# Low rows waited for late, a gate in two steps, and an order drawn again for a four-stage attention and expert block

## The chip, the cores and the metric

The kernel runs on one core of one Trainium2 chip. The metric is device microseconds of one execution; lower is better. A core has TensorE (PE), VectorE (DVE), ScalarE (ACT), GpSimd (POOL) and a queue engine (SP) that issues most DMAs. Each engine runs its own instructions strictly in order and waits on semaphores.

## What is computed

The reference takes 1024 tokens of width 512, in 4 batches of 256, through four blocks, each added to its input:

```python
x = x + attn_a(layernorm(x), Wqkv, q_ln_w, q_ln_b, k_ln_w, k_ln_b, Wout)  # causal, ALiBi, 32 heads of 16
x = x + ffn(layernorm(x), W_base, b_base, W_gate, A, B)                   # base + 2 of 8 low-rank experts
x = x + attn_b(layernorm(x), Wq, bq, Wk, bk, Wv, bv, Wo, bo)              # attends within a sequence, causal
x = x + ffn(layernorm(x), W_base, b_base, W_gate, A, B)
```

In `ffn` a gate product gives 8 logits and the experts' 8 x 16 inner values; the two largest logits, softmaxed, weigh the inner values, which a second small product adds to the base product. All is float32.

## The kernel before

The work is cut into 8 stages `g`: stages 0 to 3 are the first attention and its feed-forward part on batches 0 to 3, stages 4 to 7 the second. A stage has two halves `t` of 128 tokens. What its names mean:

- `xt`: transposes of the normed input; ACT rounds them from `ps_tr` into a high part (`xt_high`), and DVE subtracts that for a low part (`xt_low`). `at_high`/`at_low` (attention output), `x2t_high`/`x2t_low` (input of the feed-forward part, in the same tiles `at_h`, `at_l`) and `hwt_high`/`hwt_low` (weighed inner values, `hw_h`, `hw_l`) are made in the same way.
- `qkv`, `wo`, `ffn`, `ffn_low`: products with 128 token rows and 512 columns. Each chunk `c` of the inner dimension takes three matmuls, in `passes`: high rows by high weights, high rows by low weights, low rows by high weights. A wide product is 4 such chunks, each a step of its own that others may stand between. `h` is the gate: per chunk a wide matmul (both weight parts, 272 columns, L812) and a narrow one with the low rows (L813).
- `s` (32 heads a stage): scores from which DVE takes row maxima (`s_max`, two tensor instructions a head); `peak_pieces`, `peak_turn`, `peak_rows` carry the maxima into rows of `qt` by a small DMA. `st` (16 pairs of heads) computes the scores again, transposed, with the peak subtracted; ACT's `exp`, POOL's `mask`, then `pv`, `o_copy`, `o_turn`, `o_norm`, 4 heads at a time.
- `expand`: 12 DMAs for each half of the heads that spread the pieces of q and k over `qt` and `kt`. They wait for the last `st` of that half of the stage before, since `qt` and `kt` exist once.

What stands where on each engine is decided by `order_of_work`, a planner that runs when the kernel is built: every step has an engine, an assumed length and what it comes after; each engine takes the ready step of the lowest rank; the rank is the path left to the end plus an offset of its kind from the table `SHIFT`. DMA transfers go through one engine of the planner called `moves`. The planner sets the order alone; real waits are the semaphores in the code.

Of the kernel before, what the change touches and what calls it, by code (L numbers as in the profile page):

```python
# [26 lines left out]
KC = D // P  # L27
H = 32
HD = D // H
SEQ = 256  # L30
NT = SEQ // P
# [26 lines left out]
PRODUCTS = ("qkv", "wo", "ffn", "ffn_low", "h")  # L58
# [3 lines left out]
SHIFT = dict(at=(-249.5, 0.47), at_high=(-254.3, 0.25), at_low=(-15.4, -0.16), exp=(-163.7, -1.57),  # L62
             expand=(183.3, 0), expand_k=(-250.2, 0), ffn=(11.5, 0), ffn_low=(-29.9, 4.98), ffn_out=(127.5, 0),
             h=(19.2, -0.91), h_out=(-10.1, 0), hwt=(-204.7, 0), hwt_high=(120.5, 0.7), hwt_low=(389, 1.34),
             land_expand=(-29.1, -0.93), land_expand_k=(39.1, 0), land_w_load=(-14.3, 2.46),
             land_x2_load=(79.9, -0.27), land_x_load=(41.9, -0.79), land_y_store=(-33.8, 0), lift=(-140.3, 1.62),
             ln1_norm=(283.2, -0.03), ln1_power=(274.6, 0.81), ln1_stats=(551.2, -0.23), ln2_norm=(-107.4, -0.93),
             ln2_power=(139.3, 0.11), ln2_stats=(-99.4, 0.02), mask=(-51.8, -1.8), o_copy=(15.3, 0.28),
             o_norm=(-10.5, 0.97), o_turn=(-199.5, 0), peak_copy=(595.1, 1.39), peak_pieces=(-54.4, -1.2),
             peak_rows=(-27.6, 0), peak_turn=(-113.8, 0.06), piece_high=(-267.5, -0.3), piece_low=(-163.5, -1.99),  # L70
             piece_mid=(203.4, -1.25), piece_rest=(-184.7, -0.39), pv=(9.1, 0.17), qk_norm=(238.4, 0),
             qk_power=(21.1, 0.69), qkv=(10.6, -0.55), qkv_out=(-10.4, -3.95), route_exp=(-279.5, -2.22),
             route_max=(-22.9, 0), route_rank=(-427.8, 1.18), route_weight=(-478.6, 0), s=(0.7, 0),
             s_max=(-482.3, -1.05), small_constants=(-332.7, -0.81), st=(-18.3, 0.09), turn=(-66.3, -0.65),
             w_high=(-349.8, -0.09), w_load=(-87.9, 0), w_low=(80.5, 0.43), w_low_pool=(57.7, 0), wo=(-20.1, 0.47),
# [10 lines left out]
def work():  # L86
# [32 lines left out]
    for g in range(STAGES):  # L119
# [5 lines left out]
        for t in range(NT):  # L125
# [7 lines left out]
            for n in range(3):  # L133
# [17 lines left out]
                for c in range(KC):  # L151
                    add("qkv", (g, t, n, c), "PE", 0.69 if g else 0.92, first if c == 0 else [("qkv", g, t, n, c - 1)],
                        take="products" if c == 0 else None)
# [1245 lines left out]
```

## Time and profile before

| | us |
|---|---|
| median of 3 runs (lowest, highest) | 519.67 (517.86, 520.49) |
| the profiled execution | 518.45 |
| its span in the trace | 516.5 |
| busy PE / DVE / POOL / ACT | 475.1 / 364.1 / 270.8 / 266.1 |

The profiled execution lies 1.22 us under the median, and 1.95 us of it lie outside the span. PE is by far the busiest engine.

### The profile page before, as it was taken

To read this page: it belongs to the slowest core of one execution; us is meant where nothing else is said; L and a number is where in the kernel's file an instruction comes from. 1 tells how busy PE (TensorE), PEld (TensorE's weight loads), DVE (VectorE), ACT (ScalarE), POOL (GpSimd) and SP (SyncE) were. 2 spreads that over 40 slices of the span, in tenths; PEclk is the share of its full clock that TensorE was granted. 3 is DMA by queue.
4 is the path that set the end of the run, shared out by engine and by line. 5 is a ranking of instruction groups with operands and counts; after the bars stand their busy time and mean duration, and the time that the engine had idled before them with its cause. 6 is when DMAs were issued, how large, how long until landed. Compare 5 with 4: busy or idle time off the path is not lost.

```text
span 516.5 us, 11408 instructions
## 1 busy us (share of the span) xinstructions
PE 475.1 (92%) x3784; PEld 346.9 (67%) x3784; DVE 364.1 (71%) x1553; ACT 266.1 (52%) x490; POOL 270.8 (52%) x513
## 2 busy tenths in 40 slices
PE   3999588889999999899999999999999999999876
PEld 1447354447767777678867777878687878776554
DVE  3655499276956989689948894769667874886234
ACT  5574367726763587554654565336533554255420
POOL 4596658525761585426832583556535652764230
PEclk9999798899999999999999999999999999999979
DMA  8929841440036301983055205321424041700001
GB/s 266 180 76 253 207 124 45 124 125 3 2 92 195 85 3 44 243 224 65 5 148 163 69 3 146 112 75 43 125 80 126 3 108 59 205 3 24 22 0 41
DMA packets 42850, 50.57 MB, mean 98 GB/s; under 512 B 6141, under 2 KB 31485, under 8 KB 42749
## 3 DMA queue, kind: packets, MB, share of 16 engines
q1 hardware_dynamic: 39432, 47.89, 33.6%
q10 hardware_dynamic: 3360, 1.97, 1.7%
q8 instruction: 30, 0.49, 0.4%
q14 instruction: 28, 0.22, 0.1%
HBM read 20.08 MB, written 4.19 MB: 47 GB/s over the span
## 4 chain that ended last, share of the span: by engine, by line
PE 62%; DVE 17%; POOL 6%; DMA 6%; issue 3%; ACT 3%; ACTq 1%; SPq 0%; POOLq 0%; DVEq 0%
PE ps_mm L656 11%; PE ps_mm L657 10%; PE ps_mm L658 10%; PE ps_pv L765 8%; DVE masked L1178 6%; PE ps_st L739 5%; PE ps_s L721 3%; PE ps_tr L663 3%; DMA xa<-x 2%; PE ps_s L720 2%; PE ps_st L741 2%; DMA kt<-pieces_t 2%; PE ps_pv L663 2%; DVE wq_l L1107 2%; PE ps_mm L812 1%
## 5 line engine op out<-in xcount | busy, mean ns | idle before, releaser
L1178 DVE CUSTOM_DVE_ANT_0 masked<-ps_s,cbf 128x128 f32<-128x128 f32 (+1 forms) x512 | 153.4, 352 | 23.2 <-PE ps_s L721 22.5
L955 ACT ACTIVATE pt<-ps_st 128x768 f32<-128x768 f32 x128 | 103.6, 810 | 69.3 <-PE ps_st L741 55.9
L1076 POOL TENSOR_SCALAR_AFFINE_SELECT pt<-pt 128x512 f32<-128x512 f32 x128 | 82.7, 649 | 100.7 <-ACT pt L955 100.5
L720 PE MATMUL ps_s<-kt,qt 109*128 109x128 bf16 x256 | 54.5, 226 | 11.0 <-DVE pm L1178 6.3
L721 PE MATMUL ps_s<-kt,qt 109*128 109x256 bf16 x256 | 63.7, 276 | 0.0
L765 PE MATMUL ps_pv<-pt,v 128*17 128x256 f32 (+1 forms) x1024 | 54.9, 333 | 5.2 <-DVE on L1195 3.3
L739 PE MATMUL ps_st<-qt,kt 112*128 112x256 bf16 x256 | 57.9, 280 | 1.7 <-ACT pt L955 1.4
L741 PE MATMUL ps_st<-qt,kt 112*128 112x128 bf16 x256 | 49.8, 221 | 0.0
L656 PE MATMUL ps_mm<-wq_h,xt_h 128*128 128x512 f32 x104 | 48.2, 463 | 0.0
L720 PEld LDWEIGHTS ps_s<-kt,qt 109*128 109x128 bf16 x256 | 24.7, 98 | 31.3 <-DVE pm L1178 18.4
L765 PEld LDWEIGHTS ps_pv<-pt,v 128*17 128x17 f32 x1024 | 24.1, 97 | 31.3 <-issue 13.0
L1178 DVE DVE_READ_ACCUMULATOR2_ANT pm<- 128x1 f32 x512 | 42.3, 83 | 0.0
L657 PE MATMUL ps_mm<-wq_l,xt_h 128*128 128x512 f32 x104 | 42.0, 403 | 0.0
L658 PE MATMUL ps_mm<-wq_h,xt_l 128*128 128x512 f32 x104 | 41.7, 401 | 0.0
L964 ACT ACTIVATE ot<-ps_pv 128x256 f32<-128x256 f32 x64 | 24.5, 383 | 31.9 <-PE ps_pv L765 31.3
L656 PE MATMUL ps_mm<-xt_h,wq_h 128*128 128x256 f32 x128 | 40.3, 315 | 0.0
L739 PEld LDWEIGHTS ps_st<-qt,kt 112*128 112x128 bf16 x256 | 25.0, 98 | 21.9 <-issue 14.1
L1190 DVE RECIPROCAL rc<-ps_pv 128x8 f32<-128x8 f32 x64 | 13.0, 204 | 37.0 <-PE ps_pv L663 36.9
L1051 POOL TENSOR_TENSOR pieces_t<-rest,pieces_t 128x512 bf16<-128x512 f32 x32 | 37.6, 1174 | 2.7
L657 PE MATMUL ps_mm<-xt_l,wq_h 128*128 128x256 f32 x128 | 36.0, 281 | 0.0
L658 PE MATMUL ps_mm<-xt_h,wq_l 128*128 128x256 f32 x128 | 35.9, 280 | 0.0
L1047 POOL CAST pieces_t<-rest 128x512 bf16<-128x512 f32 x32 | 20.3, 633 | 20.6 <-DVE rest L1160 18.1
(145 smaller groups left out, 1172.6 us busy)
## 6 DMA issues: line engine op xcount, KB each, us to landing
qt<-pieces_t SPq DMA_DIRECT2D x96, 128.0 KB
kt<-pieces_t SPq DMA_DIRECT2D x84, 128.0 KB
stage<-wqkv SPq DMA_DIRECT2D x18, 256.0 KB, 4.2
xa<-mid SPq DMA_DIRECT2D x5, 512.0 KB, 5.0
xa<-x SPq DMA_DIRECT2D x4, 512.0 KB, 7.4
stage<-wout SPq DMA_DIRECT2D x8, 256.0 KB, 4.4
x<-x SPq DMA_DIRECT2D x4, 512.0 KB, 4.2
mid<-x SPq DMA_DIRECT2D x8, 256.0 KB, 2.6
```

Source lines behind the costliest of these rows:

```text
L656: pe.matmul(dst, a_h(c), b_h(c), start=start, stop=False)
L657: pe.matmul(dst, a_h(c), b_l(c), start=False, stop=False)
L658: return pe.matmul(dst, a_l(c), b_h(c), start=False, stop=stop)
L720: pe.matmul(bank[:, 0:P], qt[0:PEAK, h, 0:P], kt[0:PEAK, h, 0:P], start=True, stop=True)
L721: pe.matmul(bank[:, P:3 * P], qt[0:PEAK, h, P:2 * P], kt[0:PEAK, h, :], start=True, stop=True)\
L739: pe.matmul(bank[:, 0:3 * P].rearrange("p (b q) -> p b q", b=3)[:, 0:3:2, :], kt[0:ROWS, h, 0:P], qt[0:ROWS, h, :].rearrange("p (b q) -> p ...
L741: ins = pe.matmul(bank[:, P:2 * P], kt[0:ROWS, h, P:2 * P], qt[0:ROWS, h, P:2 * P], start=True, stop=True)
L765: ins = pe.matmul(ps_pv[32 * j:32 * j + HD + 1, cols], v[:, g % 2, part, h, :], rhs, start=part == 0, stop=part == 1, skip_group_check=Tru ...
L955: nc.scalar.activation(pt[:, p % PT_RING, :, :], ps_st[:, :].rearrange("p (e f) -> p e f", e=2)[:, :, 0:SEQ + P], ACT.Exp, scale=HD ** -0. ...
L1051: nc.gpsimd.tensor_tensor(part(pieces_t[:, u, 2, :, :], g, t), rest_of(g, u), part(pieces_t[:, u, 1, :, :], g, t), ALU.subtract)\
L1076: nc.gpsimd.affine_select(out=w, in_=w, compare_op=ALU.is_ge, fill=0.0, base=0, pattern=[[0, 4], [1, P]], channel_multiplier=-1).then_inc( ...
L1178: ins = nc.vector.tensor_tensor_reduce(masked[:, h % 2, part], bank[:, part], cbf[:, 3 * P - keys:3 * P], 1.0, -3.0e38, ALU.add, ALU.max, ...
```

## The change

Four things, in words. In a wide product the twelve matmuls stay, but stand in another order: with `LATE` all matmuls of the high rows come first and the four of the low rows last, and PE waits for the low rows only ahead of the third of the four steps (the second of two in a turned product); with `BY_HALF` (`wo`) this is done by the halves in which the attention output comes. The gate is cut into `h` (high rows) and `h_low`. `ffn_low` starts when `hw_h` is there and waits for `hw_l` ahead of its third matmul. The planner knows these waits, lets transfers start strictly in the order in which they were issued, and has four offsets for each kind of step (one for all stages, one by the stage's number, one for the first and one for the last stage), with new numbers. No matmul, vector instruction or DMA is added or removed.

```diff
+LATE = ((0, "h"), (0, "w"), (1, "h"), (1, "w"), (2, "h"), (2, "w"), (3, "h"), (3, "w"), (0, "l"), (1, "l"), (2, "l"), (3, "l"))
+BY_HALF = ((0, "h"), (0, "w"), (0, "l"), (1, "h"), (1, "w"), (1, "l"), (2, "h"), (2, "w"), (3, "h"), (3, "w"), (2, "l"), (3, "l"))
-SHIFT = dict(at=(-249.5, 0.47), at_high=(-254.3, 0.25), at_low=(-15.4, -0.16), exp=(-163.7, -1.57),
+SHIFT = dict(at=(-265.1, 0, -12.2, -1), at_high=(-429.3, 0, 15.4, -9.2), at_low=(-172, 0.19, 4.4, 0.2),
...
-        first, apart = shift.get(k[0], (0.0, 0.0))
-        rank[k] += first + apart * (k[1] if len(k) > 2 else 0)
+        first, apart, begin, end = (*shift.get(k[0], ()), 0, 0, 0, 0)[:4]
+        rank[k] += first
+        if len(k) > 2 or k[0] in SINGLE:
+            rank[k] += apart * k[1] + (begin if k[1] == 0 else end if k[1] == STAGES - 1 else 0)
...
-                    if best is None or rank[k] < best[0]:
-                        best = (rank[k], k)
+                    place = came.get(k, 0.0) if engine == "moves" else rank[k]
+                    if best is None or place < best[0]:
+                        best = (place, k)
...
-            def passes(dst, a_h, a_l, b_h, b_l, c, start, stop):
-
-                pe.matmul(dst, a_h(c), b_h(c), start=start, stop=False)
-                pe.matmul(dst, a_h(c), b_l(c), start=False, stop=False)
-                return pe.matmul(dst, a_l(c), b_h(c), start=False, stop=stop)
+            def passes(dst, left, right, parts, start, stop):
+
+                for n, (c, part) in enumerate(parts):
+                    ins = pe.matmul(dst, left(c, part), right(c, part), start=start and n == 0,
+                                    stop=stop and n == len(parts) - 1)
+                return ins
...
             def wo(g, t, c):
-                if c % 2 == 0:
-                    pe.wait_ge(S["atl_ready"], v_tile(g, c // 2))
+                if c == 2:
+                    pe.wait_ge(S["ath_ready"], v_tile(g, 1))
+                elif c == 3:
+                    pe.wait_ge(S["atl_ready"], v_tile(g, 1))
                 if c == 0:
+                    pe.wait_ge(S["atl_ready"], v_tile(g, 0))
                     wait_mm_free(pe, ("wo", g, t))
...
             def h_step(g, t):
-                pe.wait_ge(S["x2l_ready"], v_tile(g, t))
+                pe.wait_ge(S["x2h_ready"], v_tile(g, t))
...
-                    ins = pe.matmul(both[:, 0, :], at_l[:, t, c, :], wg[:, c, 0, :], start=False, stop=c == KC - 1,
+
+            def h_low(g, t):
+                pe.wait_ge(S["x2l_ready"], v_tile(g, t))
+                half = gate_bank(g, t)[:, 0:E + E * R]
+                for c in range(KC):
+                    ins = pe.matmul(half, at_l[:, t, c, :], wg[:, c, 0, :], start=False, stop=c == KC - 1,
                                     skip_group_check=True)
                 ins.then_inc(S["h_done"], 1)
...
                 if c == 0:
-                    pe.wait_ge(S["x2l_ready"], v_tile(g, t))
+                    pe.wait_ge(S["x2h_ready"], v_tile(g, t))
                     wait_mm_free(pe, ("ffn", g, t))
                     if g == 0:
                         pe.wait_ge(*low_done(N_LOW - 1))
-                passes(dst, lambda c: at_h[:, t, c, :], lambda c: at_l[:, t, c, :],
-                       lambda c: wb_h[:, c, :], lambda c: wb_l[:, c, :], c, c == 0, False)
+                if c == 2:
+                    pe.wait_ge(S["x2l_ready"], v_tile(g, t))
+                passes(dst, rows_of(at_h, at_l, t), weights_of(wb_h, wb_l), LATE[3 * c:3 * c + 3], c == 0, False)
 
             def ffn_low(g, t):
+                pe.wait_ge(S["hwh_ready"], g + 1)
+                dst = mm_bank(("ffn", g, t))
+                pe.matmul(dst, hw_h[:, t, :], wl_h[:, 0, :], start=False, stop=False)
+                pe.matmul(dst, hw_h[:, t, :], wl_l[:, 0, :], start=False, stop=False)
                 pe.wait_ge(S["hwl_ready"], g + 1)
...
+                pe.matmul(dst, hw_l[:, t, :], wl_h[:, 0, :], start=False, stop=True).then_inc(S["ffn_done"], 1)
```

The order of instructions at three places. First PE at the end of the program, in the last stage, from `x2t` of the first half (the transposes into `ps_tr`) on. Before:

```order
L663 MATMUL ps_tr<-ident_r,on 128x128 x4
L656 MATMUL ps_mm<-wb_h,at_h 128x512
L657 MATMUL ps_mm<-wb_l,at_h 128x512
L658 MATMUL ps_mm<-wb_h,at_l 128x512
L812 MATMUL ps_s<-wg,at_h 128x272
L813 MATMUL ps_s<-wg,at_l 128x136
```

The same place in the change:

```order
L689 MATMUL ps_tr<-ident_r,on 128x128 x4
L846 MATMUL ps_s<-wg,at_h 128x272 x4
L674 MATMUL ps_mm<-wb_h,at_h 128x512
L674 MATMUL ps_mm<-wb_l,at_h 128x512
L674 MATMUL ps_mm<-wb_h,at_h 128x512
L852 MATMUL ps_s<-wg,at_l 128x136 x4
```

The gate's high rows and a step of `ffn` with high rows alone now stand between the transposes and the first matmul that reads `at_l`, which was the third behind them.

Second PE in the attention of stage 0: `ps_s` is `s` (two matmuls a head), `ps_st` is `st` (four a pair), `ps_pv` is `pv` (from `pt`) or `o_turn` (from `ot`). Before, from head 30 of 0 to 31 on:

```order
L720 MATMUL ps_s<-kt,qt 128x128
L721 MATMUL ps_s<-kt,qt 128x256
L765 MATMUL ps_pv<-pt,v 17x256 x4
L765 MATMUL ps_pv<-pt,v 17x128 x4
L739 MATMUL ps_st<-qt,kt 128x2x128
L741 MATMUL ps_st<-qt,kt 128x128
L739 MATMUL ps_st<-qt,kt 128x2x128
L741 MATMUL ps_st<-qt,kt 128x128
L720 MATMUL ps_s<-kt,qt 128x128
L721 MATMUL ps_s<-kt,qt 128x256
L663 MATMUL ps_pv<-ident_r,ot 128x128 x2
```

In the change, from head 28 on (`ps_tr` is a transpose of stage 1's keys):

```order
L751 MATMUL ps_s<-kt,qt 128x128
L752 MATMUL ps_s<-kt,qt 128x256
L796 MATMUL ps_pv<-pt,v 17x256 x4
L796 MATMUL ps_pv<-pt,v 17x128 x4
L689 MATMUL ps_tr<-ident_r,x2 128x128 x4
L770 MATMUL ps_st<-qt,kt 128x2x128
L772 MATMUL ps_st<-qt,kt 128x128
L770 MATMUL ps_st<-qt,kt 128x2x128
L772 MATMUL ps_st<-qt,kt 128x128
L751 MATMUL ps_s<-kt,qt 128x128
L752 MATMUL ps_s<-kt,qt 128x256
L689 MATMUL ps_pv<-ident_r,ot 128x128 x2
```

The second `pv` of the stage and the seventh `st` stand behind head 28 now, with heads 29, 30 and 31 after them; before, head 31 alone came after.

Third SP's queue in stage 2, from the `expand` of its first half of the heads on (`qt` and `kt` from `pieces_t`; `mid` is a store of stage 0's result, `x2` and `xa` are loads). Before:

```order
L625 DMA qt<-pieces_t 16x8x512 x6
L616 DMA mid<-x2 128x512
L625 DMA kt<-pieces_t 16x8x512 x6
L616 DMA mid<-x2 128x512
L625 DMA qt<-pieces_t 16x8x512 x6
L610 DMA x2<-x 128x2x512
L600 DMA xa<-mid 128x2x512
L625 DMA kt<-pieces_t 16x8x512 x6
```

In the change:

```order
L642 DMA qt<-pieces_t 16x8x512 x6
L642 DMA kt<-pieces_t 16x8x512 x6
L633 DMA mid<-x2 128x512 x2
L627 DMA x2<-x 128x2x512
L617 DMA xa<-mid 128x2x512
L642 DMA qt<-pieces_t 16x8x512 x6
L642 DMA kt<-pieces_t 16x8x512 x6
```

Both loads now stand ahead of the whole `expand` of the second half of the heads, and no longer inside it.

## Rows read from the trace of the kernel before

**Rows 1.** The page, parts 1 and 2: busy time, and granted clock by fortieths.

```profile
PE 475.1 (92%) x3784; PEld 346.9 (67%) x3784; DVE 364.1 (71%) x1553; ACT 266.1 (52%) x490; POOL 270.8 (52%) x513
...
PEclk9999798899999999999999999999999999999979
```

**Rows 2.** Windows: length, busy by engine (instructions), granted clock, DMA share, GB/s.

```profile
20.00:120.00 100.00, 84.15 (x512) 51.28 (x511) 65.79 (x263) 55.25 (x107) 61.32 (x113) 0.91 0.52 134
120.00:480.00 360.00, 354.14 (x3094) 272.22 (x3093) 277.18 (x1241) 191.79 (x353) 192.80 (x370) 1.00 0.31 88
480.00:516.50 36.50, 25.70 (x157) 17.84 (x156) 13.34 (x34) 9.03 (x15) 7.21 (x12) 0.91 0.06 22
```

**Rows 3.** Timeline of DVE and PE: start, length, instruction, idle before.

```profile
491.72 0.69 DVE L1202 TENSOR_TENSOR at_l<-ps_tr,at_h 128x512 fp32r<-128x512 f32 x1 [1.83 <-ACT at_h L970]
492.47 0.79 PE L656 MATMUL ps_mm<-wo_h,at_h 128*128 128x512 f32 x1 [1.41 <-DVE at_l L1202]
...
494.34 0.63 PE L657 MATMUL ps_mm<-wo_l,at_h 128*128 128x512 f32 x1
494.77 0.63 PE L658 MATMUL ps_mm<-wo_h,at_l 128*128 128x512 f32 x1
...
497.90 0.40 PE L657 MATMUL ps_mm<-wo_l,at_h 128*128 128x512 f32 x1
498.13 0.39 PE L658 MATMUL ps_mm<-wo_h,at_l 128*128 128x512 f32 x1
```

**Rows 4.** Timeline of DVE and PE, 500 to 512 us.

```profile
500.70 0.69 DVE L1122 TENSOR_TENSOR at_l<-ps_tr,at_h 128x512 fp32r<-128x512 f32 x1 [0.50 <-ACT at_h L872]
501.44 0.51 PE L656 MATMUL ps_mm<-wb_h,at_h 128*128 128x512 f32 x1 [1.47 <-DVE at_l L1122]
...
506.54 0.23 PE L813 MATMUL ps_s<-wg,at_l 128*128 128x136 f32 x1
...
511.18 0.43 DVE L1277 TENSOR_TENSOR hw_l<-ps_tr,hw_h 128x256 fp32r<-128x256 f32 x1 [0.95 <-ACT hw_h L985]
511.66 0.51 PE L656 MATMUL ps_mm<-wl_h,hw_h 128*128 128x512 f32 x1 [0.93 <-DVE hw_l L1277]
```

**Rows 5.** Timeline of PE and DVE (maximum of head 29), 88 to 104 us.

```profile
88.84 1.48 PE L765 MATMUL ps_pv<-pt,v 128*17 128x256 f32 x16
90.87 0.31 PE L720 MATMUL ps_s<-kt,qt 109*128 109x128 bf16 x1
...
88.82 0.42 DVE L1178 CUSTOM_DVE_ANT_0 masked<-ps_s,cbf 128x256 f32<-128x256 f32 x1
...
103.39 0.22 PE L720 MATMUL ps_s<-kt,qt 109*128 109x128 bf16 x1
```

**Rows 6.** Timeline of DVE (a normed group) and PE (`pv`), stage 2.

```profile
204.12 0.29 DVE L1195 TENSOR_TENSOR on<-ps_pv,rc 128x128 f32<-128x128 f32 x1
...
211.94 0.29 DVE L1195 TENSOR_TENSOR on<-ps_pv,rc 128x128 f32<-128x128 f32 x1
...
212.37 0.84 PE L765 MATMUL ps_pv<-pt,v 128*17 128x256 f32 x16 [1.40 <-DVE on L1195]
```

**Rows 7.** Timeline of PE and SP, stages 1 and 2.

```profile
159.39 0.29 PE L739 MATMUL ps_st<-qt,kt 112*128 112x256 bf16 x1
...
181.82 0.22 PE L720 MATMUL ps_s<-kt,qt 109*128 109x128 bf16 x1
...
181.99 0.22 PE L720 MATMUL ps_s<-kt,qt 109*128 109x128 bf16 x1
...
164.50 0.43 SPq L600 DMA_DIRECT2D xa<-mid  x1
```

**Rows 8.** Windows of 4 us behind the same place, columns as in rows 2.

```profile
168.00:172.00 4.00, 4.00 (x26) 3.11 (x24) 3.84 (x20) 0.98 (x2) 1.39 (x5) 1.00 1.01 245
172.00:176.00 4.00, 3.31 (x26) 2.28 (x25) 3.87 (x21) 3.33 (x7) 1.83 (x5) 1.00 0.05 13
```

**Rows 9.** The page, part 6: what one load takes to land.

```profile
xa<-mid SPq DMA_DIRECT2D x5, 512.0 KB, 5.0
```

More of the change, by code:

```diff
@@ L61 @@
                 expand_k=(2.6, 0.6))
-SHIFT = dict(at=(-249.5, 0.47), at_high=(-254.3, 0.25), at_low=(-15.4, -0.16), exp=(-163.7, -1.57),
[L63 to L75, printed above, removed]
-             wo_out=(-25.9, 0.88), x2_bias=(-117.2, 0), x2_load=(187.6, 0.05), x2_plus=(-82.6, 0), x2t=(-104, 0),
-             x2t_high=(165.7, -0.43), x2t_low=(-225.2, -2.14), x_load=(-17.8, -1), xt=(-29.9, -3.14),
-             xt_high=(-19.4, -1.1), xt_low=(-86.2, -1.24), y_store=(-89.6, -0.71))
@@ L135, in work @@
                 direct = n < 2 and not a
-                first = [("xt_low" if g else "xt_high", g, NT - 1 if direct else t)]
+                first, ready = [("xt_high", g, NT - 1 if direct else t)], [("xt_low", g, NT - 1 if direct else t)]
                 if n == 2:
@@ L151, in work @@
                 for c in range(KC):
-                    add("qkv", (g, t, n, c), "PE", 0.69 if g else 0.92, first if c == 0 else [("qkv", g, t, n, c - 1)],
+                    add("qkv", (g, t, n, c), "PE", 0.69 if g else 0.92, first if c == 0 else [("qkv", g, t, n, c - 1)] + ready * (g > 0 and c == (1 if direct else 2)),
                         take="products" if c == 0 else None)
@@ L209, in work @@
             ends = g == STAGES - 1
-            first, held = [("at_low", g, 0 if ends else 1)], [("x2_load", g)]
+            first, held = [("at_low", g, 0)] + ([] if ends else [("at_high", g, 1)]), [("x2_load", g)]
             if g % NB == 0:
@@ L294, in order_of_work @@
     order, events, now = [], [], 0.0
+    came = {}
     while len(order) < len(steps):
@@ L349, in order_of_work @@
                         needs[u] -= 1
+                        came[u] = now
     return order, now
@@ L683, in qkv @@
                     return
-                if g == 1 and t == 0:
-                    pe.wait_ge(*low_done(KC * n + c))
+                if g == 1 and t == 0 and c == 0:
+                    for i in range(KC):
+                        pe.wait_ge(*low_done(KC * n + i))
                 elif g == NB and t == 0 and c == 0:
@@ L700, in turned_product @@
                 dst = mm_bank(("qkv", g, half, u))[:, c // 2 * SEQ:(c // 2 + 1) * SEQ]
-                for i in range(c % 2 * 2, c % 2 * 2 + 2):
-                    ins = passes(dst, lambda i: wq_h[:, u, i, cols], lambda i: wq_l[:, u, i, cols],
-                                 lambda i: xt_h[:, :, i, :], lambda i: xt_l[:, :, i, :], i, i == 0, i == KC - 1)
+                if c == 1:
+                    pe.wait_ge(S["xtl_ready"], low_no(g, NT - 1))
+                ins = passes(dst, weights_of(wq_h[:, u, :, cols], wq_l[:, u, :, cols]),
+                             lambda i, part: (xt_l if part == "l" else xt_h)[:, :, i, :],
+                             LATE[c % 2 * 6:c % 2 * 6 + 6], c % 2 == 0, c % 2 == 1)
                 if c == KC - 1:
```

65 lines of the change are left out of this document (47 added, 18 removed).

## The prediction

> **What bounds the kernel now.** I read the page first. PE is busy for 475.1 of 516.5 us, the next engine for 364.1 [rows 1]. Then a table by windows, which shows where PE's missing time lies [rows 2]: in the long middle, 120 to 480 us, PE is idle for 360 - 354.14 = 5.9 us of 360; from 20 to 120 us it is idle for 15.9 us, and in the last 36.5 us for 10.8 us. The rest, 41.4 less these 32.6, is the first 20 us. So the middle is bound by PE's own work, the front by chains in which PE waits for DVE, ACT and transfers, the end by one chain through all engines. An order that leaves PE the same work can win only from these idle stretches and from the clock, which the page shows below full in the same two places [rows 1]. Last I read the timeline at the waits, which gives each term below.
>
> **What the change leaves as it is.** PE issues the same matmuls (a wide product has twelve either way, the gate eight), with a weight load for each, as the equal counts of PE and PEld, 3784, say of before [rows 1]. That work is costed at nothing. Up to the first six heads of stage 0 all engines keep their order but for the order inside products; those products run ahead of the first head, which waits for its DMA anyway. So nothing is won or lost in the first 63 us.
>
> **Term 1, the end.** Here PE has nothing else to do, so each wait for a low part lies on the path. (a) The output product of the last stage started at 492.47, after 1.41 us of idling that the low part ended; the low part took 0.69 us from 491.72 [rows 3]. Its next three matmuls now read high rows alone and wait for what DVE itself waited for, so they start 0.70 us earlier. At the 0.43 us a matmul that stands there (494.34 to 494.77) they last 1.3 us, longer than the subtraction: the low part is there when it is asked for. (b) The same at 501.44, where PE had idled 1.47 us up to a subtraction of 0.69 us [rows 4]: gate and base product now start on the high part, 0.70 us earlier. From there PE runs without a break to the gate's last matmul at 506.54, with the same matmuls before and after the change, so this arrives whole at the router. The second half's transposes were reached at a time when their norm was done, and that norm moves up by (a). (c) The last small product waited until 511.66 for a subtraction of 0.43 us from 511.18; its first two matmuls now start when that begins, some 0.45 us earlier, and the third finds the low part ready two matmuls of 0.23 us later. The gate's first part has nothing queued behind it that was ready earlier. Sum 0.70 + 0.70 + 0.45 = 1.85, say **-1.9 us**. Bounds: the output product ran partly at 0.43 us a matmul and partly at 0.23 (497.90 to 498.13), that is at half and full clock. Should six more matmuls on the path be at half clock, 6 x 0.20 = 1.2 us are lost; should the six on the path be at full clock, as much is won. I keep -0.7 to -3.1.
>
> **Term 2, the front.** Head 31 of stage 0 could start once the maximum of head 29 was done, at 88.82 + 0.42 = 89.24, and started at 90.87 [rows 5]: in front of it stood the second `pv`, which took 1.48 us from 88.84, and an `st`. In the change that `pv` stands two heads earlier, and on DVE the norm that releases it stands behind the maximum of head 23 and no longer behind that of head 28. The eighth `st` comes after head 31 in both orders and releases the first `expand` of stage 1, after which the first head of stage 1 starts at 103.39. All of this can move up by 90.87 - 89.24 = 1.6 us. What may take it back: a transpose and its rounding on ACT now stand between that `pv` and the `exp` for which the eighth `st` waits. Between 0 and -1.6 I take **-1.3 us**: no row shows that ACT has to be late there.
>
> **Term 3, a transfer with less ahead of it.** The second `expand` of stage 2 is released by the last `st` of stage 1, at 159.39 before; the head that reads it, 16 of stage 2, came at 181.82, 22.4 us later [rows 7]. In the change only 26 steps of PE stand between them: 10 heads of some 0.17 us from start to start [rows 7], 8 steps of three matmuls of 0.23 [rows 3], two `pv` of 0.84 [rows 6], which are 8.9 us, and two `st`, an `at`, two `o_turn` and a `peak_turn`, for which I put the rest of about 10.7 us. The transfers were over at about 172.2 in the trace (share 1.01 of all engines up to 172, 0.05 of the next 4 us [rows 8]), 12.8 us after the release, with both loads in the middle of them. In the change the load of `x2` is issued much earlier, and the load of `xa` just ahead. So the wait lies between nothing and 12.8 - 10.7 = 2.1 us; with one load of two beside it I take **+0.8 us**. The far end: the whole landing of an `xa` load, 5.0 us [rows 9], behind which the `expand` would have to stand, on top of the 12.8 which I keep as they are: +7.1.
>
> The Trainium skill (DMA: Bandwidth & Descriptors, section Queues, rings and completion order) says that descriptors of one issuing engine's ring are taken in ring order, and that several queues share each DMA engine packet by packet. By that rule a load issued by SP just ahead of an `expand` on SP delays it by its whole transfer, not by a share, and the term would be nearer to 5 us than to 0.8. No run here shows yet which.
>
> **Term 4, the change of weights.** In stage 2 DVE also splits the second attention's weights. The fifth `pv` stood idle for 1.40 us until 212.37 because a norm on DVE ended at 212.2; that group of 4 heads was normed 7.8 us after the one before (204.12 to 211.94) [rows 6]. In the change PE has 2.6 us more work between head 31 of stage 2 and this `pv` (a transpose, the router's transposes, the attention's transposes and the last small products stand ahead of it), DVE some 1.3 us more ahead of that norm. So the wait shrinks by 1.3; I take **-1.0 us**, with bounds of -1.4 (the whole wait) and +0.5 (DVE later than counted).
>
> **Sum.** -1.9 - 1.3 + 0.8 - 1.0 = -3.4 us. The profiled execution of 518.45 (span 516.5) becomes 515.05; the median of the runs, 1.22 us above it, becomes 519.67 - 3.4 = **516.3 us**. The other waits of the middle, 5.9 us less those named, may go either way by some 2 us, which I put into the range.
>
> **Rivals.** (A) *The end alone.* Term 2 is swallowed: the front after 92 us hangs on ACT and on transfers, and the head at 103.39 waits as long as before. Then terms 3 and 4 cancel and term 1 stays: 517.8. For it speaks that the order up to head 5 is unchanged, and that the front lost its time to a chain of several engines. (B) *The front gives much more.* PE is idle for 15.9 us there [rows 2]; the redrawn order also puts `st` ahead of `pv` behind pair 8, which lets ACT's `exp` follow each other more closely. A quarter of that idle time, 4 us, on top of the sum gives 512.3. Against it: DVE's maxima bind part of this stretch, and their number is the same. (C) *The `expand` of stage 2 comes late*, the other side. PE stands at head 16 until the transfers land. With the far end of term 3 instead of its +0.8 the sum is -3.4 + 6.3 = +2.9: 522.6. It decides from a landing of about 19.5 us after the last `st` on (12.8 seen): then it has eaten the other three terms, 4.2 us, and the 2.6 us of the bound. The trace, with 12.8 us and both loads in between, speaks against so late a landing. By the ring order that the Trainium skill states, named above, the load goes ahead whole, which speaks for it.
>
> **How the numbers follow.** The forecast has 0.50, (A) 0.22, (B) 0.15, (C) 0.13. Half a per cent, 2.6 us, is about what these runs can tell from no change: faster is below 517.1, slower above 522.3. The forecast's own range is 513.5 to 518.5; some 0.7 of it is below 517.1, 0.35. (B) adds all of its 0.15, (A) 0.05: **faster 0.55**. **Same 0.32** is the rest of the forecast and of (A). **Slower 0.13** is (C). The range to hold the time 8 times in 10 reaches towards (B) and half into (C): 511.0 to 521.5. All good ends together (-3.1 - 1.6 + 0 - 1.4 - 2) would give 511.6 on the median and without (B); all bad ones (-0.7 + 0 + 7.1 + 0.5 + 2) 528.6, which I leave out as unlikely together.
>
> **What would show it.** In the profile after: the last output product begins right behind ACT's rounding and no wait on `at_l` or `hw_l` is left at the end; the stretch from the last `pv` to the end is about 1.9 us shorter. The first head of stage 1 starts near 102. Head 16 of stage 2 shows a wait on a DMA of `kt` under 2 us. No `pv` in stage 2 waits over 0.5 us for DVE. PE's idle time in the middle stays near 6 us. The prediction is wrong if head 16 waits over 5 us, if PE's clock is low for more of the front or the end than before, or if the middle shows new waits of PE in each stage: low rows that come later than a product's third step would stand there as waits on `xt_l` or `at_l`.

## The result, and the profile after

The changed kernel takes 512.71 us (511.85 to 514.0, 4 runs) against 519.16 us (517.86 to 520.49): ratio 0.9881, 95% interval 0.9853 to 0.9908, that is 6.4 us less. Forecast was 3.4 us less. A second measurement, beside the first experiments, gave 0.9854 (0.9822 to 0.9886). Ratios here leave out executions that are over 1.5% above the fastest of their kernel. The profiled execution of the changed kernel (514.0) lies 1.3 us above its median, the one of before 0.7 under its own, so these two traces show only 4.4 us of the difference.

First the page of the changed kernel, parts 1 and 2, beside [rows 1]:

```profile
PE 472.8 (92%) x3784; PEld 347.2 (68%) x3784; DVE 364.2 (71%) x1553; ACT 264.3 (52%) x490; POOL 272.0 (53%) x513
...
PEclk9999789799999999999999999999999999999989
```

The same instructions, nearly the same busy times. The windows of [rows 2], the last to the end of the span:

```profile
20.00:120.00 100.00, 84.85 (x512) 52.04 (x511) 64.11 (x263) 54.87 (x105) 63.26 (x114) 0.90 0.51 134
120.00:480.00 360.00, 354.50 (x3114) 273.64 (x3116) 280.24 (x1244) 192.10 (x356) 193.09 (x370) 1.00 0.30 88
480.00:512.10 32.10, 23.27 (x146) 16.36 (x138) 11.95 (x32) 7.60 (x13) 7.24 (x12) 0.95 0.06 22
```

In 20 to 120 us nothing is won, 15.2 us of idle time on PE after 15.9. In the middle the same 360 us hold 20 matmuls more (3114 after 3094), with 5.5 us idle after 5.9: the middle is faster, though its idle time hardly fell. In the last window PE was idle for 10.8 us, now for 8.8; but at 480 us the changed kernel is some 2 us further on in its program, and from the first `at` of stage 7 to the end it is 10.8 and 9.2.

**The end**, where the prediction went wait by wait. What PE waited for, in all, times, longest; first the kernel before from 480 us on, then the changed one:

```profile
PE ps_mm L656 <- DVE at_l L1122: 1.5, 1, 1.5
PE ps_mm L656 <- DVE at_l L1202: 1.4, 1, 1.4
PE ps_pv L765 <- POOL pt L1076: 1.1, 1, 1.1
PE ps_mm L656 <- DVE hw_l L1277: 0.9, 1, 0.9
```

```profile
PE ps_pv L796 <- POOL pt L1118: 1.3, 1, 1.3
PE ps_s L846 <- ACT at_h L914: 0.7, 1, 0.7
PE ps_mm L674 <- ACT at_h L1012: 0.7, 1, 0.7
...
PE ps_mm L876 <- ACT hw_h L1027: 0.5, 1, 0.5
```

The three waits that DVE's subtractions ended are now ended by ACT's roundings, and are shorter by 0.72, 0.72 and 0.46 us (from 1.41, 1.47 and 0.93 in [rows 3] and [rows 4]). The timeline of the changed kernel:

```profile
489.57 0.50 PE L674 MATMUL ps_mm<-wo_h,at_h 128*128 128x512 f32 x1 [0.69 <-ACT at_h L1012]
...
491.08 1.05 PE L674 MATMUL ps_mm<-wo_h,at_l 128*128 128x512 f32 x2
...
497.45 0.77 PE L846 MATMUL ps_s<-wg,at_h 128*128 128x272 f32 x4 [0.75 <-ACT at_h L914]
...
507.21 0.50 PE L876 MATMUL ps_mm<-wl_h,hw_h 128*128 128x512 f32 x1 [0.47 <-ACT hw_h L1027]
507.55 0.40 PE L877 MATMUL ps_mm<-wl_l,hw_h 128*128 128x512 f32 x1
507.78 0.39 PE L879 MATMUL ps_mm<-wl_h,hw_l 128*128 128x512 f32 x1
```

The matmuls that read `at_l` and `hw_l` (at 491.08 and 507.78) come without a wait of their own, as forecast.

**Where the time went, by stretches.** For each kernel the table gives the time between the first matmuls of some steps, subtracted from their rows in its timeline. For instance, head 16 of stage 1 and the first `at` of stage 7, before and then in the changed kernel:

```profile
124.23 0.22 PE L720 MATMUL ps_s<-kt,qt 109*128 109x128 bf16 x1
...
480.58 0.38 PE L781 MATMUL ps_tr<-ident_r,on 128*128 128x128 f32 x2
```

```profile
123.71 0.22 PE L751 MATMUL ps_s<-kt,qt 109*128 109x128 bf16 x1
...
477.97 0.38 PE L812 MATMUL ps_tr<-ident_r,on 128*128 128x128 f32 x2
```

"Over price" is the time of the middle's first part beyond the price of the steps in it (each kind of step at the lower quartile of its distance to the next step over six traces; these prices are an estimate). It holds more than idling: the waits of 0.2 us or more that the timelines name for PE in this part come to 3.3 us before and in the old order with late waits, and to 2.6 and 3.3 in the two executions of the changed kernel. "Clock" is the granted clock of 480 to 509 us.

| | start to head 0 | head 0 to head 16 of stage 1 | from there to `at` of stage 7 (the middle) | over price, head 16 of stage 1 to head 16 of stage 3 | `at` to the end | clock |
|---|---|---|---|---|---|---|
| before | 56.6 | 67.7 | 356.3 | 7.5 | 35.9 | 0.88 |
| changed | 57.7 | 66.1 | 354.3 | 5.2 | 34.1 | 0.94 |
| changed, again | 57.7 | 63.8 | 354.6 | 5.5 | 33.2 | 1.00 |
| old order, late waits | 56.6 | 66.3 | 356.2 | 7.5 | 34.5 | 0.88 |
| new order, old waits | 56.6 | 63.1 | 364.4 | | 37.6 | 0.88 |

The middle is 0.3 us apart in the two executions of the changed kernel (and 0.6 between the kernel before and the run with late waits in stage 7 alone, which is the same up to there). Head 0 to head 16 does not repeat so well: this part alone differs by 2.3 us between two executions of the changed kernel. The middle gave 2.1 us (1.8 in the second execution) where I had forecast 0.2 (terms 3 and 4); that is the step that failed.

### The profile page after: what moved, and what is told of

It is laid out like the page before. It is cut to its first block, busy times and chain, and to the rows that moved or that the text cites. A ratio compares the mean times of both kernels' runs of the same rounds, so it can differ in the third digit from the quotient of the medians.

```text
span 512.1 us, 11414 instructions
## 1 busy us (share of the span) xinstructions
PE 472.8 (92%) x3784; PEld 347.2 (68%) x3784; DVE 364.2 (71%) x1553; ACT 264.3 (52%) x490; POOL 272.0 (53%) x513
## 4 chain that ended last, share of the span: by engine, by line
PE 70%; POOL 9%; DVE 9%; DMA 4%; issue 4%; ACT 3%; ACTq 1%; SPq 0%; POOLq 0%
PE ps_mm L674 32%; PE ps_pv L796 9%; PE ps_st L770 5%; PE ps_s L752 4%; PE ps_tr L689 4%; PE ps_s L751 3%; PE ps_mm L705 2%; PE ps_st L772 2%; PE ps_pv L689 2%; DMA kt<-pieces_t 2%; DVE masked L1220 2%; POOL pieces_t L1093 2%; PE ps_tr L812 1%; POOL pt L1118 1%; PE ps_mm L846 1%
## 5 line engine op out<-in xcount | busy, mean ns | idle before, releaser
L751 PE MATMUL ps_s<-kt,qt 109*128 109x128 bf16 x256 | 54.8, 226 | 8.4 <-DMA kt<-pieces_t 4.5
L674 PE MATMUL ps_mm<-wq_h,xt_h 128*128 128x512 f32 x104 | 46.0, 443 | 0.0
L674 PE MATMUL ps_mm<-wq_l,xt_h 128*128 128x512 f32 x104 | 44.3, 426 | 0.0
L751 PEld LDWEIGHTS ps_s<-kt,qt 109*128 109x128 bf16 x256 | 24.6, 98 | 28.2 <-issue 14.6
L1006 ACT ACTIVATE ot<-ps_pv 128x256 f32<-128x256 f32 x64 | 24.6, 384 | 33.2 <-PE ps_pv L796 33.1
L770 PEld LDWEIGHTS ps_st<-qt,kt 112*128 112x128 bf16 x256 | 25.1, 98 | 24.2 <-ACT pt L997 11.3
L674 PE MATMUL ps_mm<-xt_h,wq_h 128*128 128x256 f32 x128 | 38.1, 320 | 0.0
L674 PE MATMUL ps_mm<-xt_h,wq_l 128*128 128x256 f32 x128 | 33.1, 281 | 0.0
L674 PE MATMUL ps_mm<-wq_h,xt_l 128*128 128x512 f32 x104 | 33.1, 414 | 0.0
L1054 POOL TENSOR_SCALAR ve<-mv 128x1 f32<-128x1 f32 x32 | 7.6, 238 | 42.1 <-DVE mv L1156 40.5
L917 ACT ACTIVATE rest<-ps_tr,bias_t 128x128 f32<-128x128 f32 x64 | 24.1, 458 | 9.9 <-PE ps_tr L689 9.9
L674 PE MATMUL ps_mm<-wo_h,at_h 128*128 128x512 f32 x64 | 27.0, 422 | 0.8 <-ACT at_h L1012 0.7
```

The lines of the kernel that those rows point to most:

```text
L674: ins = pe.matmul(dst, left(c, part), right(c, part), start=start and n == 0, stop=stop and n == len(parts) - 1)
L751: pe.matmul(bank[:, 0:P], qt[0:PEAK, h, 0:P], kt[0:PEAK, h, 0:P], start=True, stop=True)
L770: pe.matmul(bank[:, 0:3 * P].rearrange("p (b q) -> p b q", b=3)[:, 0:3:2, :], kt[0:ROWS, h, 0:P], qt[0:ROWS, h, :].rearrange("p (b q) -> p ...
L1006: nc.scalar.activation(ot[:, :], ps_pv[:, 0:SEQ], ACT.Copy).then_inc(S["o_copied"], 1)
```

## The experiments

Where an order is made by hand, the planner's list is written out in the kernel and single steps are moved in it; "old order" is the list of before with `h_low` right behind `h`. All use the new code for products and waits but the third of the first group, and the fourth up to stage 7.

**Waits against order.** The changed kernel again; old order with new waits; new order with old waits; old order with late waits in stage 7 alone. The waits are undone so (in `qkv`, `wo`, `ffn`, `ffn_low` alike; `cond` is `False` or `g == STAGES - 1`):

```diff
+EARLY = tuple((c, part) for c in range(4) for part in "hwl")
+def late(g):
+    return cond
-                pe.wait_ge(S["x2h_ready"], v_tile(g, t))
+                pe.wait_ge(S["x2h_ready" if late(g) else "x2l_ready"], v_tile(g, t))
...
-LATE[3 * c:3 * c + 3]
+(LATE if late(g) else EARLY)[3 * c:3 * c + 3]
```

> The changed kernel once more, beside the three parts. Both theories: the same time as before in this measurement, a ratio of 0.988 to the kernel before (0.985 to 0.991). Its second trace shows how much the start of the first matmul and of head 0 differ from one execution to the next; the first trace had the first matmul at 9.13 us, the kernel before at 8.21, and I expect differences of up to 1 us that are no part of the change.

> Order of all steps as before (the gate's second half right behind its first), but products with the low rows last and waited for late. Theory 1 (late waits pay only where nothing else is left to do, in the last stage): -1.9 us, 517.3, ratio 0.996. Theory 2 (late waits pay in every stage and are the bulk of the 6.4 us): 513 to 514, ratio 0.988 to 0.990.

> The new order of all steps, but each product takes its chunks one after the other with the low rows third in each and waits for them before its first matmul, as before. Theory 1: what is missing against the changed kernel is the end's 1.9 us, so 514.6, ratio 0.991. Theory 2: nearly all is lost, 517.5 to 519, ratio 0.997 or above.

> Order of before, late waits and high rows first in stage 7 alone. Both theories: the end's 1.9 us, 517.3, ratio 0.996. Theory 1 has this equal to the run with late waits in every stage, within 0.5 us; theory 2 has it 3 us or more slower than that. In the trace the stretch from the first attention transpose of stage 7 to the end should be 1.9 us under the 35.9 us of before.

Measured: 0.9854; 0.9932 (0.9894 to 0.9969); 1.0117 (1.0076 to 1.0158); 0.997 (0.9938 to 1.0002). Late waits in the old order left its middle at 356.2 us, so they pay nothing there; the end took 34.5 and 34.6 us (35.9 before) at the same clock of 0.88, so they pay 1.3 to 1.4 us there, alike with late waits everywhere and in stage 7 alone. That is theory 1; the intervals of the two ratios overlap. But the new order with old waits is 6 us *slower* than before, past what either theory had. What PE waited for in it from 120 to 480 us:

```profile
PE ps_mm L1119 <- DVE at_l L1437: 4.2, 4, 1.9
PE ps_mm L945 <- issue: 1.9, 1, 1.9
...
PE ps_mm L945 <- DVE at_l L1517: 1.7, 1, 1.7
PE ps_mm L1149 <- DVE hw_l L1592: 1.2, 1, 1.2
```

These are waits for low rows, 7 us without the one put down to "issue". The new order puts products close behind their roundings, since its planner knows that the low rows may come later. So order and waits are one change, not two that add up: apart they are worth -3.5 and +6 us, together -6.4 and -7.6 in the two measurements.

**The front alone, and cuts.** The list is the new order up to a step, then the old order of all that is left.

```diff
-    plan, _ = order_of_work()
+    plan = new[:new.index(cut)] + [k for k in old if k not in new[:new.index(cut)]]
```

The cuts: `("s", 1, 16)`, `("s", 3, 16)`, `("s", 2, 16)`, `("s", 7, 16)`.

> Late waits, the new order up to head 16 of stage 1, and the order of before for all that is left. Theory 1 (the new order of the front gives nothing but work put off, 1.7 us of it, which is then done later): as the old order with late waits, 516.2, ratio 0.993, and head 16 of stage 1 comes 58.5 us after head 6 of stage 0 (59.9 in the old order). Theory 2 (the front is where the order gains): 514, ratio 0.989 or under.

> Late waits; the new order up to head 16 of stage 3, the order of before for what is left. Theory 1 (what the new order gains in the middle lies in stages 2 and 3, where DVE also splits the new weights): the stretch from head 16 of stage 1 to the first attention transpose of stage 7 takes 354 to 354.8 us, as in the changed kernel, 1.5 to 2.2 under the old order's 356.2, and the time is within 1 us of the changed kernel's, ratio 0.986 to 0.988. Theory 2 (it is spread over all stages): 355.5 or more, ratio 0.990 or more.

> The same with the cut at head 16 of stage 2. Theory 1a (the gain is in the first half of it, where the old order's two waits of st for their maxima, 0.42 and 0.57 us, are): middle about 355. Theory 1b (it is behind head 16 of stage 2, in the start of stage 3): middle 356.2 as in the old order.

> The same with the cut at head 16 of stage 7: the new order but for the end. Theory 1 (the new order of the end gives under 0.5 us beside the late waits): the stretch from the first attention transpose of stage 7 to the end takes 33.6 with half-clock in one stretch, 34.5 with it in two, as the old order with late waits did. Theory 2 (the order of the end is worth a us or more): 35 or more.

The front alone: 0.995 (0.992 to 0.998), middle 356.9, no better than the old order; theory 1. Cut at head 16 of stage 3: 510.85, 0.9839 (0.9788 to 0.989), middle 354.8: all of the new order's gain, and theory 1 again. Its head 16 of stage 1 and first `at` of stage 7:

```profile
118.03 0.22 PE L1014 MATMUL ps_s<-kt,qt 109*128 109x128 bf16 x1
...
472.81 0.38 PE L1075 MATMUL ps_tr<-ident_r,on 128*128 128x128 f32 x2
```

Cut at head 16 of stage 2 (one execution): middle 358.0, with 59.2 us from head 16 of stage 2 to head 16 of stage 3 as in the old order. So the gain is not in the first half alone; theory 1a fails. Theory 1b's 356.2 is not met either: this mix of the two orders costs 1.8 us more. Cut at head 16 of stage 7 (one execution): 34.0 us from the `at` to the end at a clock of 0.94, where the new order took 34.1 at that clock. The old order has some 0.5 us of work ahead of that `at` which the new one has behind it, so head 16 of stage 7 is the fairer start: from there to the end it is 57.6 to 58.0 us in three executions with the new order and 57.8 to 58.2 in four with the old one, all at 0.94. The order of the end gives some 0.3 us beside the late waits, under theory 1's bound of 0.5.

**Single waits filled in the middle.** First in the old order (two norms and a `pv` earlier), then in the new one (twelve steps, and four of these on DVE alone).

```diff
 PE, old: s(0,28)
+pv(0,1)
 st(0,5) s(0,29) s(0,30)
-pv(0,1)
 DVE, old: s_max(0,26)
+o_norm(0,0)
...
 DVE, old: w_low(30)
+o_norm(2,3)
```

> The order of before with the late waits, and three steps moved by hand. Front: the norm of the first 4 heads of stage 0 stands on DVE behind the maximum of head 26 (before 28), and the second pv on PE behind head 28 (before 30), as in the changed kernel, but without the transpose of stage 1's keys that stands behind that pv there. From head 6 to head 31 of stage 0 both orders took 26.3 to 26.7 us in five traces. Theory 1 (the move was worth its 1.6 us, and the transpose, which waits for ACT, took it back): 25.0 to 25.4 us here. Theory 2 (DVE's maxima and the chain through ACT set this stretch whatever stands between): 26.5 again. Stage 2: the norm for the fifth pv stands on DVE behind the eleventh split of the new weights in place of the last. Theory 1 (the fourth term of the prediction: this wait of 1.40 us is on the path): the wait goes and the stretch from head 16 of stage 1 to the first attention transpose of stage 7, 356.2 us in both traces of the old order, becomes 354.8. Theory 2 (the next wait takes its place): 356.

```diff
 DVE, new: piece_rest(3,1,1)
+o_norm(2,2)
-w_low(28)
 route_weight(1) xt_low(4,0)
+w_low(28)
 w_low(29)
+hwt_low(1)
 w_low(30)
+o_norm(2,3)
 PE, new (first of the two runs only): each of st(2,5) st(2,12) st(3,7) st(4,5) st(4,10) st(6,9) and hwt(5) 1 to 2 steps later
```

> The changed kernel with twelve steps moved by one to three places at PE's remaining waits in the middle: two norms and a hw_l subtraction ahead of splits of weights on DVE in stage 2; six st and one hwt one or two steps later on PE, behind work that is ready. The waits in question are 1.15, 0.87, 0.91, 0.60, 0.60, 0.43, 0.43, 0.44 and 0.42 us, 5.8 in all. Theory 1 (in the middle PE's own work is the bound, so a wait filled comes out one for one): the stretch from head 16 of stage 1 to the first attention transpose of stage 7 falls from 354.3 to 349 to 351, and the time to 508 or 509, ratio 0.979. Theory 2 (each filled wait comes back as the next one, the chain behind it being late): under 1 us of gain, ratio 0.985.

> The changed kernel with four steps of DVE in stage 2 moved: the norms for the fourth and fifth pv and the hw_l subtraction ahead of splits of the new weights. In the run with twelve moved steps the pv came 1.5 us sooner by this, and head 0 of stage 3 1.1 us sooner, before a half-clock stretch and moved st steps hid the rest. Theory 1 (filled waits on DVE stay filled): 66.1 to 66.6 us from head 16 of stage 2 to head 16 of stage 3 become 65.0 to 65.5, middle 353.3, ratio 0.984 beside 0.986. Theory 2 (they come back at the next wait, as in the other stages): no gain in this stretch.

The old order: 0.9941 (0.9913 to 0.9968), middle 356.3, theory 2. The `pv` no longer waits, and behind it the trace has new waits:

```profile
213.96 0.50 PE L1143 MATMUL ps_mm<-wl_h,hw_l 128*128 128x512 f32 x1 [0.56 <-DVE hw_l L1583]
222.26 0.22 PE L1015 MATMUL ps_s<-kt,qt 109*128 109x128 bf16 x1 [0.51 <-DMA kt<-pieces_t]
```

The front part of this run took 25.1 us from head 6 to head 31, as theory 1 has it. Other runs with this part as in the changed kernel took 25.2, 25.6 and 27.5; they line up by the granted clock, as the account of term 2 below shows.

The new order: 0.9855 (0.981 to 0.99) and 0.9873 (0.9831 to 0.9915), as without the moves; theory 2 both times. From head 16 of stage 3 to the `at`, PE has five waits of 0.2 us or more in the changed kernel, 0.26 to 0.74 us (2.1 in all). With the twelve moves these are gone, five others of 0.22 to 0.56 us (2.2 in all) have come, and the time is 238.5 us after 238.4. (The whole middle of that trace is 356.8 us; from 221 to 226 us its clock was granted 0.66.) One pair of places shows how, the changed kernel first, then the one with twelve moves:

```profile
427.70 0.44 PE L689 MATMUL ps_tr<-ident_r,hs 128*128 128x128 f32 x2 [0.74 <-DVE hs L1315]
```

```profile
424.22 0.47 PE L936 MATMUL ps_mm<-wb_h,at_h 128*128 128x512 f32 x1 [0.56 <-DVE rest L1464]
...
431.26 0.28 PE L1032 MATMUL ps_st<-qt,kt 112*128 112x256 bf16 x1 [0.47 <-ACT pt L1259]
```

The wait of `hwt` is gone and two others have come. With the four moves on DVE alone the gain of stage 2 went into one wait for the small DMA of the maxima, 0.26 and 1.01 us in the changed kernel:

```profile
221.16 0.27 PE L1032 MATMUL ps_st<-qt,kt 112*128 112x256 bf16 x1 [1.76 <-DMA qt<-nmt]
```

What repeats is that a step which has its operand sooner, as the `pv` of [rows 6] would have, finds the next one late.

**Stage 3 started sooner.** In the old order DVE idles for 2.52 and 1.33 us ahead of the maxima of stage 3. Three tries on the old order and one on the new. In the first the heads stand some steps earlier still than shown here for the others; the fourth edit is the first one's, on the new order, with the moves of norms and `hw_l` from above:

```diff
 PE, old, second and third run: o_turn(2,5)
+s(3,0) s(3,1)
 st(2,14)
+s(3,2)
 qkv(3,1,2,2)
+s(3,3)
 pv(2,6) st(2,15)
-s(3,0) s(3,1)
+s(3,4)
 qkv(3,1,2,3)
+s(3,5)
 DVE, old, third run: w_low(28)
+piece_rest(3,1,1)
 w_low(29) w_low(30)
-piece_rest(3,1,1)
+o_norm(2,3)
 SP, old, first run: expand(2,1,1)
+expand(3,0,0)
 w_load(31) w_load(32)
+expand(3,0,1)
 SP, old, third run: w_load(35)
+expand(3,0,1)
```

> Old order with late waits, one stretch redone by hand: on SP the first expand of stage 3 stands ahead of the weight loads that wait for DVE's splits, and heads 0 to 5 of stage 3, with their maxima, stand among the last st of stage 2 and no longer behind them. In the old order DVE is full up to 213 us and from 220 us on, and in between it idles 2.52 and 1.33 us, the second time until head 0 of stage 3. Theory 1 (in stages 2 and 3 DVE is the bound, and the hole ahead of stage 3's heads is what the new order closes): the stretch from head 16 of stage 1 to head 16 of stage 3 falls from 116.8 us by 1.5 to 2.5, the rest stays, middle 354 to 354.8 where the old order has 356.2. Theory 2 (waits come back as with the norm moved alone): 356.

> The changed kernel with the same edits (expand of stage 3 ahead of weight loads on SP, heads 0 to 4 of stage 3 two to three us earlier), and two norms and the hw_l subtraction of stage 2 ahead of splits on DVE. In the changed kernel DVE is busy for 6.0 of the 10 us from 210 on. Theory 1: 1 to 2 us more, middle 352.5 to 353.5 after 354.3, ratio 0.983 beside 0.986 for the changed kernel. Theory 2: middle 354.3 or more, no gain.

> Old order with late waits; only heads 0 to 5 of stage 3 and their maxima moved: heads 0 and 1 stand ahead of the fifteenth st of stage 2, four more around the sixteenth (before: all behind it). No queue is touched. Theory 1 (the hole on DVE ahead of stage 3's heads is what the old order loses): DVE's idle 1.33 us ahead of the first maximum and PE's waits for maxima behind it (0.75 and 0.39) shrink, and the stretch from head 16 of stage 1 to head 16 of stage 3 falls from 116.8 us to 115.3 to 116.0. Theory 2 (the expand of stage 3 lands no sooner than head 0 ran, since its last piece is late on DVE): head 0 waits for a transfer of kt by what it was moved, 1.5 to 2.5 us, and the stretch stays at 116.5 or more.

> Old order with late waits and the heads of stage 3 among the last st as in the run with these alone, and three more edits: the last rest of stage 3's pieces stands on DVE two splits of weights earlier, the expand that it releases stands on SP ahead of three weight loads more, and the norm of the fifth pv stands ahead of two splits. Theory 1 (stage 3 starts late because its last piece is late on DVE and its transfer late on SP): the second part of that expand is issued near 209.5 us after 211.55, and the stretch from head 16 of stage 1 to head 16 of stage 3 falls to 114.5 to 115.3, most of what the new order gains there (115.9 with 1.5 us more work of PE in it). Theory 2: 116.5 or more.

None was faster than its base. With `expand` ahead of the weight loads: 1.0175 (1.0149 to 1.0202) and 1.0084 (1.0052 to 1.0116). The rounding of the weights on ACT then waited for its load, and the router's exponential and the `exp` of a pair stood behind it:

```profile
213.43 0.63 ACT L1173 ACTIVATE wq_h<-stage 128x512 fp32r<-128x512 f32 x1 [10.02 <-DMA stage<-wqkv]
213.96 0.20 ACT L1284 ACTIVATE el<-zl 128x16 f32<-128x16 f32 x1
214.19 0.81 ACT L1260 ACTIVATE pt<-ps_st 128x768 f32<-128x768 f32 x1
```

With the heads alone moved (one execution, 522.73), head 0 of stage 3 waited for its transfer, theory 2, but for longer than its 1.5 to 2.5 us, and the stretch took 123.8 us:

```profile
220.21 0.27 PE L1014 MATMUL ps_s<-kt,qt 109*128 109x128 bf16 x1 [4.12 <-DMA kt<-pieces_t]
```

With heads, pieces and the transfer sooner: 0.9978 (0.9944 to 1.0011), 117.8 us from head 16 of stage 1 to head 16 of stage 3 where the old order has 116.8. My theory that the pieces or the heads are what the new order gains by falls.

**The loads ahead of the `expand`** (rival C):

```diff
 SP, new: y_store(0,1)
-x2_load(1) x_load(4)
 expand(2,1,0) expand(2,1,1)
+x2_load(1) x_load(4)
```

> The changed kernel with one edit: the loads of x2 and xa stand on SP behind the second expand of stage 2, no longer ahead of it. In the changed kernel head 16 of stage 2 showed no wait, 10.9 us after the release. Theory 1 (a load ahead delays the expand, and the lead just covers it): landing is over 1.5 us or more sooner, head 16 comes no earlier, and the time from head 16 of stage 1 to the first attention transpose of stage 7 stays 354.3 to 354.6. Theory 2 (the load costs the expand nothing): landing ends as late as before, about 11 us after the release.

One execution, 525.56, middle 366.1: 12 us lost by a way that neither theory had. The statistics of the next stage's norm stand on DVE among the maxima of stage 2, and waited for the load that was now late:

```profile
173.89 0.69 DVE L1416 BATCH_NORM_STATS2 st<-xa 128x6 f32<-128x512 f32 x1 [9.90 <-DMA xa<-mid]
```

**The planner's rule for transfers alone.**

```diff
-                    place = came.get(k, 0.0) if engine == "moves" else rank[k]
+                    place = rank[k]
```

> The changed kernel with one line of the planner undone: transfers start by rank again and not in the order of their issue; the table of offsets and all waits are the new ones, so the planner draws another order (a third of PE's steps stand at other places). Theory 1 (the offsets were drawn for the rule and fit nothing else): slower than the old order with late waits, over 518. Theory 2 (the rule is what makes the order better, whatever the table): between 513 and 516. Theory 3 (the rule is of no account): 512.7 as with it.

520.0, 1.0028 (1.0004 to 1.0051): theory 1. The table without the rule it was made for gives back the whole gain. Its one trace is of an execution of 2527 us and is not read here, so where the time goes is not shown.

## Why the prediction was right in sign and wrong in size

The step that failed is the middle. Terms 3 and 4 together were put at -0.2 us and came out at -2.1 and -1.8: term 3 priced a wait that is not there, and term 4 took the length of one wait for what redrawing a whole stretch would give.

**Term 1, the end, -1.9: right in mechanism, and its total partly by luck.** The three waits shrank by 0.72, 0.72 and 0.46, the forecast having 0.70, 0.70 and 0.45. From `at` to the end it is -1.8 us in the first trace. The experiments divide that: 1.3 to 1.4 at an unchanged clock, the rest by the clock, which the bounds had allowed for. In the old order with late waits the three waits are as short, but 0.27 us come back as a wait of the second half's transposes, whose norm the prediction took for done. In the second trace, with the clock full throughout, it is -2.7.

**Term 2, the front, -1.3: not seen in the two traces compared, whose clock differs.** From head 6 to head 31 of stage 0 the two profiled executions took 26.60 and 26.56 us; head 31 did not move up by 1.6. In the place of the second `pv` stands now the transpose that the caveat named, `peak_turn` waits for POOL, and head 31 again for a maximum:

```profile
87.25 0.29 PE L758 MATMUL ps_tr<-cbf,nms 128*128 128x128 bf16 x1 [0.59 <-POOL nms L1112]
...
87.84 1.48 PE L796 MATMUL ps_pv<-pt,v 128*17 128x256 f32 x16
89.25 1.11 PE L689 MATMUL ps_tr<-ident_r,x 128*128 128x128 f32 x4
...
91.81 0.23 PE L751 MATMUL ps_s<-kt,qt 109*128 109x128 bf16 x1 [0.35 <-DVE pm L1220]
```

But PE's clock was not alike. The windows from head 6 to head 31, columns as in [rows 2], of the kernel before, the changed one, and the run cut at head 16 of stage 2, which has the same front:

```profile
64.27:90.87 26.60, 21.97 (x164) 13.15 (x165) 25.00 (x122) 18.83 (x39) 19.02 (x39) 0.92 0.27 84
```

```profile
65.25:91.81 26.56, 22.39 (x161) 14.22 (x161) 22.55 (x118) 17.05 (x38) 18.74 (x39) 0.87 0.22 63
```

```profile
62.87:88.06 25.19, 20.93 (x161) 13.34 (x162) 22.61 (x117) 17.30 (x38) 18.68 (x39) 0.94 0.26 78
```

With the new front it took 25.2 us at a clock of 0.94 (in the run with twelve moves too), 25.6 to 26.6 at 0.82 to 0.87 and 27.5 at 0.77. The old order took 26.6 to 26.7 at any clock from 0.82 to 0.92, and 25.1 at 0.93 once the `pv` and its norm were moved. So this part of the term came out at about -1.4 where the clock allowed it; that compares single executions. The first head of stage 1 came 48.5 and 46.3 us behind head 0 in the two executions of the changed kernel, 46.8 before: from head 31 on it took 14.4 and 14.6 us at a clock of 0.76 and 0.77, 12.5 before at 0.91. Head 16 of stage 1 is 1.6 us earlier after head 0 all the same, but it has 2 steps less ahead of it and 1 more, some 0.9 us less of work, and from head 0 of stage 1 on the clock was 1.00 after 0.92; and the new front alone made no kernel faster, by ratios that tell no 1.3 us. Whether term 2 is in the measured time stays open.

**Term 3, the `expand` of stage 2, +0.8: there is no wait.** The changed kernel's SP and head 16:

```profile
162.48 0.37 SPq L617 DMA_DIRECT2D xa<-mid  x1
162.95 3.84 SPq L642 DMA_DIRECT2D qt<-pieces_t  x6
166.88 4.72 SPq L642 DMA_DIRECT2D kt<-pieces_t  x6
...
173.47 0.22 PE L751 MATMUL ps_s<-kt,qt 109*128 109x128 bf16 x1
```

The lead was 10.9 us (10.7 counted), and the transfers were over 10.4 us after the release (share 0.73 up to 173, nothing behind it), not 12.8. Rival C is refuted. The Trainium skill (DMA: Bandwidth & Descriptors, section Queues, rings and completion order) says that descriptors are taken in ring order; from that I had put the load's whole transfer on top. The trace agrees as to the order, since the load moves first, from 163.5 to 166 at up to 363 GB/s. But it costs far less than its 5.0 us to landing: behind it the `expand` runs at a share of 1.06 to 1.21 (0.7 in the run with the loads behind it), so it catches up, and what it needs by itself is the 8.6 us that SP takes to issue it. What I should have asked of these loads is who waits for them: with the loads late the loss was 12 us.

**Term 4, stage 2, -1.0: the stretch gained twice that, and not by the named wait.** In the changed kernel the fifth `pv` no longer waits, but the fourth does, and `hw_l` behind it, against the sign that no `pv` of stage 2 would wait over 0.5 us:

```profile
208.07 0.84 PE L796 MATMUL ps_pv<-pt,v 128*17 128x256 f32 x16 [1.08 <-DVE on L1237]
...
211.75 0.50 PE L879 MATMUL ps_mm<-wl_h,hw_l 128*128 128x512 f32 x1 [0.71 <-DVE hw_l L1319]
```

In the old order filling that wait brought nothing, since `hw_l` and the transfer of stage 3 were late behind it. The new order takes 2.0 to 2.3 us less over the price of its steps from head 16 of stage 1 to head 16 of stage 3, and 6.3 us after 6.1 in all stages behind: so the gain of the middle sits in terms 3 and 4 together, -2.1 for the forecast -0.2. The sum of the terms as they came out is -1.8 (end), -2.1 (middle) and, with wide scatter, -1.6 (front, of it 0.9 by work put off), -5.5 us; the rest to 6.4 is within what executions differ by. (Head 0 itself came 1.1 us later in both traces of the changed kernel; over all traces read here it came at 54.8 to 59.2 us.) That work put off in front costs nothing in the middle is argued from the table, not shown by itself; with the new front alone the middle was 356.9.

**What stays open.** Which steps of stages 2 and 3 make the difference. The traces show where most of it sits: behind heads. Of the 64 heads from head 16 of stage 1 to head 16 of stage 3, 24 have another head right behind them in the old order, 13 in the new. From a head's second matmul to PE's next one takes 0.11 us there as a rule, 0.03 ahead of a `qkv` step, and more where the next head waits for a maximum; summed over the 64 it is 8.4 us before, 8.6 in the old order with late waits, 6.6 and 6.9 in the changed kernel and 6.4 in the one cut at stage 3. That spreading the heads out is the cause was not tested by itself. DVE is busy for 9.4 to 9.8 of every 10 us from 190 to 210 in both orders, and each single cure (norm, heads, pieces, transfer) gave its time back at the next step, or lost more. Only the whole redrawn stretch, from head 16 of stage 1 to head 16 of stage 3, gained. Waits of `hwt` and `st` in stages 4 to 6 likewise come out one behind the other. Of the versions built, the one that is new up to head 16 of stage 3 and old behind has the lowest ratio (0.9839), but its interval holds the changed kernel's.

## What to carry to other kernels

A wait that is the last of a chain with nothing else to do can be priced by its length: three of them shrank by 1.90 us where 1.85 was forecast, of which the stretch kept 1.3 to 1.4 at an unchanged clock. A wait in a stretch where PE and DVE are nearly full cannot: filling it showed the next one, and its length bounds nothing. When an edit relaxes a wait and redraws the order for it, do not price the two apart; here the order was worth -3.5 us with the waits and +6 without them. Before a load is moved on a queue, look for its first reader on every engine that works in order: two loads of a few us cost 12 through DVE's, and weight loads held up by an `expand` cost some 10 through ACT's.

## What the hardware showed that I had not expected

PE's clock in the front falls to half in stretches whose place differs between executions of one kernel. In 54 to 64 us it was granted 0.66 and 1.00 in two executions of the changed kernel, in 94 to 106 us 0.72 in both and 1.00 in the run cut at head 16 of stage 3, which has the same front. Over 54 to 124 us it was 0.85 and 0.90 in the two executions of the changed kernel, which took 66.1 and 63.8 us from head 0 to head 16 of stage 1. At the end it was granted 0.88, 0.94 or 1.00, and the last stretch took 34.5, 34.1 or 33.2 us with late waits. Differences under 2 us in such a kernel are read from stretches at the same clock, not from the span.
